# A mixture-of-experts combine: GpSimd adds the two rows that ScalarE scaled, in the last four groups

**Profiler page.** One profiled execution on the slowest core, in us unless ns is written; L12 is line 12 of the kernel. 1 busy time (PEld: TensorE's weight loads), 2 busy tenths in 40 slices (PEclk: granted clock), 3 DMA queues, 4 the chain that ended last, 5 costly groups with the idle time before them and its releaser, 6 DMA issues. The chain is left out here.

```text
span 2334.2 us, 26858 instructions
## 1 busy us (share of the span) xinstructions
PE 1804.8 (77%) x7430; PEld 1249.4 (54%) x7430; DVE 1363.6 (58%) x2593; ACT 888.9 (38%) x1939; POOL 1548.8 (66%) x1568
## 2 busy tenths in 40 slices
PE   4679999887777876876456599999999999951345
PEld 3545555555445544554336467767676666741323
DVE  6457545457667776776669334246456353653398
ACT  2433545453454444535315232232323233221144
POOL 2277777777777777777740477777777777777620
PEclk8889999998888998997775599999999999985555
DMA  5463333344545445445438722232322223253664
GB/s 178 156 219 100 102 101 100 102 141 138 166 131 153 148 129 166 135 130 177 152 84 279 273 48 58 42 97 42 81 58 65 72 42 81 42 156 89 175 200 150
DMA packets 197801, 289.22 MB, mean 124 GB/s; under 512 B 43782, under 2 KB 148323, under 8 KB 196386
## 3 DMA queue, kind: packets, MB, share of 16 engines
q0 software_dynamic: 63792, 121.66, 20.9%
q1 hardware_dynamic: 95458, 121.11, 15.7%
q10 hardware_dynamic: 38416, 44.96, 5.8%
HBM read 201.81 MB, written 85.80 MB: 123 GB/s over the span
## 5 line engine op out<-in xcount | busy, mean ns | idle before, releaser
L804 POOL DMA_INDIRECT ag_msg<-xn_tab,step_src x832 | 841.3, 1011 | 253.7 <-issue 244.6
L1738 POOL DMA_INDIRECT edge_rows<-hx_d,gat_src x656 | 633.1, 965 | 209.9 <-issue 205.0
L825 DVE TENSOR_TENSOR acc<-acc,ag_ps 128x257 f32 x832 | 351.6, 423 | 342.6 <-PE ag_ps L1058 217.7
L1058 PE MATMUL ag_ps<-ag_msg,ag_hot 128*128 128x257 f32 x1664 | 469.4, 426 | 99.2 <-DVE acc L825 38.2
L1058 PEld LDWEIGHTS ag_ps<-ag_msg,ag_hot 128*128 128x128 f32 x1664 | 325.7, 209 | 239.1 <-DVE acc L825 108.4
L1914 PE MATMUL ex_psF<-co_rows 128*128 128x448 f32 x896 | 346.3, 544 | 32.9 <-DMA ex_b<-in_b_dram 25.0
L1231 ACT ACTIVATE gat_self<-iota_row,step_nloc 128x128 f32<-128x128 f32 x832 | 254.4, 388 | 253.9 <-issue 130.3
L1926 PE MATMUL ex_psY<-co_rows 128*128 128x256 f32 x1568 | 345.4, 381 | 7.3 <-ACT co_rows L1973 7.2
L1852 DVE TENSOR_TENSOR hi_one_low<-hi_numbers,hi_low 128x2048 bf16<-128x2048 f32 x64 | 146.3, 2286 | 308.3 <-PE hi_ps L1933 308.2
L1926 PEld LDWEIGHTS ex_psY<-co_rows 128*128 128x128 f32 x1568 | 295.7, 190 | 54.1 <-ACT co_rows L1973 15.1
L1914 PEld LDWEIGHTS ex_psF<-co_rows 128*128 128x128 f32 x896 | 169.3, 191 | 192.7 <-issue 150.6
(11 more groups left out here) (366 smaller groups left out, 2052.4 us busy)
## 6 DMA issues: line engine op xcount, KB each, us to landing
y_d<-co_rows ACTq DMA_DIRECT2D x28, 896.0 KB, 4.1
co_rows<-y_d SPq DMA_DIRECT2D x28, 896.0 KB, 11.4
ag_msg<-xn_tab,step_src POOLq DMA_INDIRECT x832
xnT<-base_d SPq DMA_DIRECT2D x7, 1792.0 KB, 10.4
edge_rows<-hx_d,gat_src POOLq DMA_INDIRECT x656
base_d<-xnT ACTq DMA_DIRECT2D x7, 1024.0 KB, 6.2
sums_d<-edge_rows SPq DMA_DIRECT2D x5, 1344.0 KB, 5.7
xg<-in_x_dram SPq DMA_DIRECT2D x7, 896.0 KB, 5.7
```

The costliest lines, as they stand in the source:

```text
L804: pool.indirect_dma_start(msg[:, q, u, 0:D], None, c.xn_tab, bass.IndirectOffsetOnAxis(ap=t.idx[:, at:at + 1], axis=0)).then_inc(s_g[q], 16)
L825: V.tensor_tensor(own, own, bank[u % BANKS][:, 0:ROWW], ALU.add).then_inc(s_acc, 1)
L1058: nc.tensor.matmul(bank[u % BANKS][:, 0:ROWW], hot[:, k, u, :], msg[:, k, u, :], start=True, stop=True).then_inc(s_mm, 1)
L1738: pool.indirect_dma_start(G[:, j % RING, w, :], None, c.hx_d, bass.IndirectOffsetOnAxis(ap=plan.idx[:, at + w:at + w + 1], axis=0)).then_i ...
```

**Timings so far.**

| what | before |
|---|---|
| time, median of 3 (lowest to highest) | 2337.96 us (2337.64 to 2340.33) |
| the profiled execution: its own time | 2336.25 us |
| its span, first to last instruction | 2334.2 us |
| VectorE busy over the span | 1363.6 us (58%) |
| TensorE, matmul | 1804.8 us (77%) |
| ScalarE busy | 888.9 us (38%) |
| GpSimd busy | 1548.8 us (66%) |
| last 150 us, share of the chain that ended last: additions of ScalarE's rows (L2333) | 15.2% |
| the same, multiply-adds of rows 2 and 3 (L2328) | 15.1% |
| the same, addition of the bias (L2336) | 8.8% |

**Computes.**

```python
out = jnp.zeros_like(x)
for ei in range(NUM_EXPERTS):                      # 4 experts
    g = jnp.where(topk_i == ei, w, 0.0).sum(-1)    # the gate of each node
    hh = jax.nn.gelu(x @ W1[ei] + b1[ei], approximate=False)
    out = out + g[..., None] * (hh @ W2[ei] + b2[ei])
...
x = x + ffn(layernorm(x))
```

**Change tried.** In groups 3 to 6 GpSimd waits until ScalarE has scaled both of the group's rows 0 and 1, and adds row 1 into row 0. VectorE then adds the bias from PSUM first, and adds GpSimd's sum last; that last addition now raises `s_sum`. In groups 0 to 2 nothing changes.

```diff
+        s_pair = c.sem("co_pair")
...
+                for g in range(CUT, GROUPS):
+
+                    pool.wait_ge(s_term, BY_ACT * g + BY_ACT)
+                    rows = [buf[g % NB][:, e].rearrange("p t d -> p (t d)") for e in range(BY_ACT)]
+                    nc.gpsimd.tensor_tensor(rows[0], rows[0], rows[1], ALU.add).then_inc(s_pair, 1)
...
-                    for e in range(BY_ACT):
-                        v.wait_ge(s_term, BY_ACT * g + e + 1)
-                        V.tensor_tensor(rows[EXPERTS], rows[EXPERTS], rows[e], ALU.add)
+                    if g < CUT:
+                        for e in range(BY_ACT):
+                            v.wait_ge(s_term, BY_ACT * g + e + 1)
+                            V.tensor_tensor(rows[EXPERTS], rows[EXPERTS], rows[e], ALU.add)
+                            v.drain()
+                    v.wait_ge(s_bias, g + 1)
+                    last = V.tensor_tensor(rows[EXPERTS], rows[EXPERTS], ps_b[:, 0:GT * D], ALU.add)
+                    if g >= CUT:
                         v.drain()
-                    v.wait_ge(s_bias, g + 1)
-                    V.tensor_tensor(rows[EXPERTS], rows[EXPERTS], ps_b[:, 0:GT * D], ALU.add).then_inc(s_sum, 1)
+                        v.wait_ge(s_pair, g - CUT + 1)
+                        last = V.tensor_tensor(rows[EXPERTS], rows[EXPERTS], rows[0], ALU.add)
+                    last.then_inc(s_sum, 1)
```

**Effect.** The edit cost 0.75% of the run time.

The change makes the kernel slower: 2353.06 us (2344.10 to 2361.97, 10 runs) against 2336.72 us before (2331.05 to 2341.10, 10 runs), ratio 1.0075, 95% interval 1.0056 to 1.0095, or 13 to 22 us.

The account below looks back on a forecast made before the run. VectorE was taken to bound the last groups: group 3 +1.7 us, plus 5.2 us lost in three outputs because GpSimd's addition stops the multiply-adds, is +6.9 us, giving 2345 us, range 2335.5 to 2348.5.

Parts of the forecast that it names:

- the mechanism of the last four groups: Groups 3 to 6: VectorE's multiply-adds stand still for 3.75 us while GpSimd's addition reads SBUF; +6.9 us with group 3.
- What bounds the stage: Groups 4 to 6: VectorE sets the end, 12.0 us per output; the change takes one addition per group off it.
- GpSimd's addition takes about 3.75 us: GpSimd's addition of row 1 into row 0: 3.0 to 4.5 us from the fill's rate, 3.75 taken as an estimate.
- Group 3 gets 1.7 us longer: Group 3: GpSimd ends at 2293.2, so the last addition ends at 2295.2 instead of 2293.57, +1.7 us.
- The bias shows once an addition is gone: Groups 4 to 6: bias addition starts 6.5 us behind the previous sum, output ends at 10.7; only 1.3 us saved each.
- GpSimd's addition falls into the multiply-adds and stops them: Groups 4 to 6: multiply-adds stand still for 3.75 us, 13.75 us per output, 1.75 lost each, 5.2 in three.
- Together +6.9 us: Last four groups: group 3's +1.7 us and 5.2 us lost in three outputs, giving 2345 us in all.
- If nothing blocked: Last four groups: the engines don't stop each other; 1.7 - 3.9 us leaves about 2336 us in all.
- If GpSimd got in only behind the multiply-adds: Groups 4 to 6: GpSimd's addition runs after the multiply-adds; about 12 us per output, total near 2340 us.

**Why the prediction was wrong.**

The measured time is 2353.06 us, the prediction was 2345 with a range up to 2348.5. The direction was right, at a stated chance of little over one half, and so was the mechanism of the last four groups. What failed was the premise beneath the sum: it took the time before and added only what happens in the last four groups, so that all ahead of the changed lines counted as unchanged, a term of 0. It measured 9.5 us by the medians (16.3 - 6.8), more than half of the loss of 16.3 us.

The loss has two causes:

- **VectorE and GpSimd shut each other out while both read SBUF: this turns the last four groups into 6.8 us lost.** A multiply-add of 0.48 us took 4.26 us while GpSimd's addition of 3.96 us ran. With GpSimd held back until the fourteen multiply-adds of a group were done, these took 5.79 us again instead of 9.5; with a GpSimd fill of 3.08 us, which reads nothing, begun in the midst of them, 5.79 us too. The 6.8 us are a balance: group 3 ends 1.96 us later; in the other three outputs the saved addition brings 12.0 us down to 10.6 (measured with the fill), 4.2 us gained; and the exclusion brings 10.6 up to 13.6, 9.0 us lost.
- **A GpSimd addition behind the gathers makes the program ahead of it slower: 9.5 us by the medians, 12.9 us when the changed kernel was run again.** It stayed when GpSimd was held back (0.74% more for last groups only 1.7 us longer) and was gone when a fill stood in place of each addition. Four GpSimd additions of one column, added to the kernel before where the change has its own, cost 0.58% (0.30 to 0.86), and four copies of one column 0.59% (0.38 to 0.79), though in both traces the last four groups took 45.84 us as before. Four fills of one column there measured a ratio of 1.0004, four additions at the start of the program 1.0003: no loss. So additions or copies on GpSimd, placed behind the gathers, are shown to bring this loss. By which way is not shown.

Point by point:

- *What bounds the stage.* Said: VectorE, 12.0 us per output, one addition of 2.1 us taken off. In groups 4 to 6 the chain of waits after still runs through VectorE's multiply-adds and additions. Right.
- *GpSimd's addition takes about 3.75 us.* Measured 3.96 to 4.03, so 0.2 to 0.3 too low. The Trainium skill, "GPSIMD Engine Reference", "Elementwise — side-by-side cycle accounting", has 4497 ns for 2048 columns, an estimated 3.9 us here; the traces agree with it.
- *Group 3 gets 1.7 us longer*, as GpSimd's addition stands alone behind ScalarE. Measured 1.96 (11.80 instead of 9.84 us).
- *The bias shows once an addition is gone*: an undisturbed output takes 10.7 us, not 9.9. With the fill in place of GpSimd's addition it took 10.6 us, with VectorE idle 0.79 us for TensorE each time; with VectorE's new order alone, without GpSimd, that wait was the same and the last four groups took 5.1 us more. Right.
- *GpSimd's addition falls into the multiply-adds and stops them*: 13.75 us per output, 5.2 us lost in three. Measured 13.6, and 4.9: the multiply-adds grew by 3.7 us for an addition of 3.96. The Trainium skill, "SBUF — State Buffer", "Who interferes with whom", says that a VectorE instruction with two SBUF inputs contends with a GpSimd instruction that reads SBUF and not with one that only writes it, and that the order of issue decides which of the two stands. The traces agree with the first two: 4.26 us for the multiply-add, 5.79 us for fourteen of them beside the fill. On the order they agree where it is clear: a one-column GpSimd addition that came 0.06 us behind a VectorE addition took 2.02 us instead of 0.19, and in groups 5 and 6 of the changed kernel the held multiply-add started 0.13 and 0.07 us behind GpSimd's addition. In group 4 its record starts 0.03 us ahead of GpSimd's and it was held all the same, so starts this close don't tell which was issued first.
- *Together +6.9 us.* The last four groups measured 6.8 and 6.9 longer in two traces of the changed kernel. That it fits so closely is in part luck, as group 3 was taken 0.3 too short and the three outputs 0.3 too long. The term that was missing is the one for everything ahead, taken as 0 and measured as 9.5 us; with it 2337.96 + 6.9 + 9.5 comes to 2354. The range had no room for it, since all of its cases were variants of the last four groups.
- *The other cases.* If nothing blocked, about 2 us faster: the fill gained 4.7 us by the medians and 3.1 in the last four groups, where GpSimd reads nothing. If GpSimd got in only behind the multiply-adds, an output of 12 us and about 2 us lost: held back to that point it gave 11.9 us and 1.7 us in the last four groups, but 13.7 us in all, for the same missing term.

What stays open is how an instruction that runs behind the gathers bears on them. By running it can't act on what came earlier in the same execution. What an execution leaves behind in GpSimd for the next, or where the program's parts come to lie, are two ways that would fit a loss that depends on the place of the instruction and varies from run to run (the kernel with additions of one column spread over 28 us in 10 runs, with fills over 9 in 12, the kernel before over 17 in 28). Neither was tried. Nor is it separated whether the additions and copies matter because they read SBUF or because the kernel before has none of their kind on GpSimd, while it has fills. What the traces show is a last link, and a part of the loss only: gathers held until VectorE's scans end. Of gathers over 4 us there were three in the changed kernel, four when it was run again, two in the kernel with four copies, and none in the kernel before. In the changed kernel the held gathers account for 7.6 of the 16.1 us by which the gathers of that stage grew; the rest is spread over gathers and gaps.

**What to carry to other kernels.**

Before an elementwise operation that reads SBUF goes to GpSimd, look at what VectorE does in those microseconds: if VectorE's operation has both inputs in SBUF, count GpSimd's duration into VectorE's path. Here GpSimd's addition didn't slow VectorE's addition of the bias, which has one input in PSUM (2.02 us as before). After such a move compare the two traces stage by stage from their start, above all where GpSimd issues gathers back to back: the larger part of this loss stood ahead of the lines that were changed. And when work that hid a wait is taken away (here one addition in front of the bias), work out the wait first: it left 1.4 of 2.1 us per output (10.6 instead of 12.0 us with the fill).

**What the runs showed of the hardware that was not expected.**

- Four GpSimd additions or copies of 128x1 at the end of a program of 2.3 ms made it 0.58% and 0.59% slower, ahead of themselves; four additions of 128x1 at its start, or four fills at its end, did not.
- A GpSimd gather of 0.94 us can take 3.1 to 5.4 us when it starts within a row of VectorE's scans. All 17 such gathers in ten traces ended 0.82 to 0.84 us behind a last scan. Most gathers within scans are not held: 38 of 41 in the changed kernel took 1.3 us or less.
- The exclusion holds for single instructions and goes both ways: of fourteen multiply-adds exactly one bore GpSimd's 4 us (4.18 to 4.26 instead of 0.48, ending 0.28 us behind GpSimd's addition), and a one-column copy or addition on GpSimd waited out a VectorE addition (2.04 and 2.02 us instead of 0.19).
